# Writing an attention value product in four parts, where the next step reads them, with one copy for four

**Trace summary.** The page is one execution under the profiler, slowest core; times in us unless marked ns, Lnnn a source line. Parts: engine busy times, 40 slices in busy tenths (PEclk is TensorE's granted clock), DMA queues, the critical chain, the costliest instruction groups (busy, mean ns, idle before and its releaser), DMA issues. The chain is left out here.

```text
span 604.2 us, 14686 instructions; the slowest of 8 cores (597.9 to 604.2 us)
## 1 busy us (share of the span) xinstructions
PE 489.8 (81%) x5794; PEld 338.6 (56%) x5794; DVE 397.6 (66%) x892; ACT 317.6 (53%) x671; POOL 184.2 (30%) x168
## 2 busy tenths in 40 slices
PE   4797368887653699999999899999999765599996
PEld 2695036665541357666567566565565542367874
DVE  2765566687435646887887967867867447946673
ACT  2553123555531547668668678778778434153432
POOL 1440123222000614424425415325235035302330
PEclk9899667899855769999999999999999957799998
DMA  8901430000005321142033034024001015178700
GB/s 223 282 28 18 109 116 6 15 10 19 2 0 196 130 78 37 26 143 87 22 116 117 18 100 138 15 74 167 15 16 38 3 45 164 52 227 203 215 1 10
DMA packets 29268, 49.58 MB, mean 82 GB/s; under 512 B 4752, under 2 KB 22032, under 8 KB 28304
## 3 DMA queue, kind: packets, MB, share of 16 engines
q1 hardware_dynamic: 28928, 48.52, 27.3%
q10 hardware_dynamic: 272, 0.13, 0.1%
HBM read 35.82 MB, written 6.42 MB: 70 GB/s over the span
## 5 line engine op out<-in xcount | busy, mean ns | idle before, releaser
L973 POOL TENSOR_TENSOR s_cs<-s_cs,s_sn 128x512 f32<-128x512 f32 x56 | 70.6, 1271 | 199.0 <-DVE s_sn L1041 199.0
L687 PE MATMUL psum<-s_wqkv,s_ya 128*128 128x512 f32 x168 | 93.4, 658 | 20.3 <-DMA s_wqkv<-in_l_wqkv 16.7
L982 POOL TENSOR_TENSOR s_qn<-s_cs,s_rn 128x512 f32<-128x512 f32 x52 | 54.3, 1053 | 33.5 <-DVE s_rn L1059 33.4
L869 ACT ACTIVATE s_sq<-psum 128x512 f32<-128x512 f32 x56 | 33.4, 597 | 57.8 <-PE psum L687 57.3
L687 PEld LDWEIGHTS psum<-s_wqkv,s_ya 128*128 128x128 f32 x168 | 27.7, 202 | 48.8 <-DVE s_sn L1041 23.4
L1037 DVE TENSOR_TENSOR s_cs<-psum,s_tab 128x512 f32<-128x512 f32 x56 | 38.5, 687 | 24.6 <-ACT s_sq L869 24.3
L677 PE MATMUL psum<-pack_first,s_qn 128*128 128x128 f32 x224 | 38.0, 296 | 12.3 <-DVE s_qn L982 6.1
L959 ACT ACT_TABLE_LOAD x32 | 41.1, 1283 | 0.6
L925 ACT ACTIVATE s_va<-psum 64x256 f32<-64x256 f32 x96 | 36.4, 379 | 8.7 <-PE psum L687 7.5
L1052 DVE TENSOR_REDUCE s_ss<-s_sq 128x8 f32<-128x512 f32 x56 | 36.9, 679 | 4.3 <-ACT s_sq L869 3.8
L1041 DVE TENSOR_TENSOR s_sn<-psum,s_tab 128x512 f32<-128x512 f32 x56 | 38.1, 680 | 0.0
(11 more groups left out here) (396 smaller groups left out, 1166.3 us busy)
## 6 DMA issues: line engine op xcount, KB each, us to landing
s_wqkv<-in_l_wqkv SPq DMA_DIRECT2D x6, 1536.0 KB, 8.6
rel_d<-s_raw SPq DMA_DIRECT2D x8, 768.0 KB, 4.8
s_vb<-s_va SPq DMA_DIRECT2D x72, 65.0 KB, 2.0
s_rel<-rel_d SPq DMA_DIRECT2D x8, 512.0 KB, 6.3
s_w<-in_l_w SPq DMA_DIRECT2D x8, 384.0 KB, 8.5
s_wo<-in_l_wo SPq DMA_DIRECT2D x6, 512.0 KB, 8.4
s_expert_weights<-in_l_wg SPq DMA_DIRECT2D x8, 192.0 KB, 5.9
s_expert_weights<-in_l_wu SPq DMA_DIRECT2D x8, 192.0 KB, 6.0
```

Of the source, the lines that this page charges most:

```text
L687: pe.matmul(wide_bank(kind, u), ya[:, tile(s)], wqkv[:, (s // 2) % 2, cols(i * U + g, BANK)], start=True, stop=True).then_inc(sem(done), 1)
L869: act.activation(sq[:, kind, :], wide_bank(("q", "k")[kind], u), ACT.Square).then_inc(sem(("q_squared", "k_squared")[kind]), 1)
L973: engine.tensor_tensor(cs[:, kind, u % 3, :], cs[:, kind, u % 3, :], sn[:, kind, u % 2, :], ALU.add).then_inc(sem(("q_sum", "k_sum")[kind] ...
L982: engine.tensor_tensor(qn[:, kind, u % 2, :].rearrange("p (h d) -> p h d", h=8), cs[:, kind, u % 3, :].rearrange("p (h d) -> p h d", h=8), ...
```

**Starting point.**

- Median of 3 runs: 605.47 us (603.69 to 610.19)
- The profiled execution's own time: 605.98 us
- Its span (slowest core, 4; others 597.9 to 602.0): 604.2 us
- Level 2's stretch, 220 to 460 us: PE / DVE / ACT / POOL busy: 230.00 / 182.96 / 174.19 / 93.74 us
- Granted TensorE clock there: 1.00
- Whole span: PE / DVE / ACT / POOL busy: 489.8 / 397.6 / 317.6 / 184.2 us

**Task.**

```python
for i in range(6):
    h = shift_tokens(x)
    q, k, v = split(h @ Wqkv[i])           # 256 tokens x (3 * 16 * 64)
    q, k = rotary(l2norm(q) * qs), rotary(l2norm(k) * ks)
    attn = softmax(mask(q @ look(k).T * 8))    # 32 queries x 64 keys per window
    x = (attn @ look(v)) @ Wo[i] + x
    x = ffn(shift_tokens(x)) + x
```

**Patch.** In level 2, the one value product of 128 tokens by 512 columns becomes four of 64 tokens by 256 columns: for each half of the tokens (`c`) and each parity of heads (`e`). Its output goes to partitions 64e to 64e+63 and columns 256c to 256c+255 of the same bank, the order in which the weighing reads. ScalarE then copies the whole bank with one instruction, as level 1 did already, in place of four that moved 64 partitions by 256 columns each.

```diff
+            def project_values(u):
+
+                s, g = divmod(u, U)
+                wide_free("v", u)
+                at, weights = wide_bank("v", u), wqkv[:, (s // 2) % 2, cols(2 * U + g, BANK)]
+                for c in range(2):
+                    for e in range(2):
+                        heads_of_e = weights.rearrange("p (j e d) -> p e j d", j=4, e=2)[:, e, :, :]
+                        mm = pe.matmul(at[DH * e:DH * e + DH, cols(c, BANK // 2)],
+                                       ya[:, bass.ds(s % 2 * P + DH * c, DH)], heads_of_e,
+                                       start=True, stop=True, skip_group_check=True)
+                mm.then_inc(sem("v_in"), 1)
...
-                "v": lambda u: project(u, 2, "v", "v_in"), "turn_q": turn_q, "turn_k": turn_k, "scores": scores,
+                "v": project_values if narrow else lambda u: project(u, 2, "v", "v_in"), "turn_q": turn_q, "turn_k": turn_k, "scores": scores,
...
                 src = wide_bank("v", u)
-                if not narrow:
-                    act.activation(va[:, r, :].rearrange("p (h d) -> p h d", h=8)[:, :, 0:DH],
-                                   src.rearrange("p (h d) -> p h d", h=8), ACT.Copy).then_inc(sem("v"), 1)
-                    return
-                for c in range(2):
-                    for e in range(2):
-                        last = act.activation(
-                            va[DH * e:DH * e + DH, r, :].rearrange("p (c j d) -> p c j d", c=2, j=4)[:, c, :, 0:DH],
-                            src[DH * c:DH * c + DH, :].rearrange("p (j e d) -> p e j d", j=4, e=2)[:, e, :, :],
-                            ACT.Copy)
-                last.then_inc(sem("v"), 1)
+                act.activation(va[:, r, :].rearrange("p (h d) -> p h d", h=8)[:, :, 0:DH],
+                               src.rearrange("p (h d) -> p h d", h=8), ACT.Copy).then_inc(sem("v"), 1)
```

**Forecast.** It took level 2 as bound by a chain passing between PE, DVE and ACT, none of them free. The copy's 2.4 to 5.4 us saving and a neutral product made 605.5 less about 4: 601.5 us, range 596.5 to 606.5.

**Effect.** The edit cost 0.67% of the run time.

| | before | after |
|---|---|---|
| Median | 604.47 us | 609.1 us |
| Ratio of after to before, 95% interval | | 1.0067 (1.005 to 1.0083) |
| Profiled execution's own time, span of its slowest core | 605.98, 604.2 us | 608.77, 605.7 us |
| 220 to 460 us: PE / DVE / ACT / POOL busy | 230.00 / 182.96 / 174.19 / 93.74 | 231.50 / 181.86 / 154.89 / 93.07 us |
| Ten stage intervals of level 2 (see below), median of the 8 cores | 231.42 us | 234.15 us |

The kernel became slower by 0.5 to 0.83%, 3.0 to 5.0 us. ScalarE lost 19.3 us of work in that stretch of 240 us, and the chain grew.

A forecast was written before the change was run, and what follows sets the result against it.

The forecast's parts named there:

- the wide copy: ScalarE's value copy in level 2: one 128x512 copy of 592 ns for four totalling 1.55 us, 0.96 us less per unit.
- the parts run side by side: On TensorE, the four value parts overlap in different column halves of the array, keeping the product at 0.98 us.
- That they would run one after another: Four wide parts not overlapping on TensorE: 0.9 us more per value product, about 622 us; slower by over 1% had 0.12.
- the square of the second unit's q, and after it VectorE's rotation: After the first unit's copy, ScalarE's square starts at most 0.66 us earlier; VectorE's 0.45 us wait shrinks, winning 0.2 to 0.45.
- I count the product as neutral, 0.98 us as before: TensorE's four-part value product in level 2 adds no time, staying at 0.98 us despite twice the columns.
- The rows that I took as proof that parts overlap: Level 1 profile rows: 128*64 pairs started 10 ns apart and lasted 0.32 us each, taken as running side by side.
- the 0.2 to 0.45 us reach the chain in every one of twelve stages: In level 2, the saving after the first unit's copy shortens each of twelve stages, 2.4 to 5.4 us in all.

**Why the prediction was wrong.**

I forecast 601.5 us, 4 us faster; the kernel took 609.1 us for 604.47, 0.67% slower.

The main cause: the weights of a product are not loaded behind a running product of another form, and the split value product has another form than its neighbours. In four parts it has the form 128*64 (64 columns of TensorE's array), and what stands next to it is 128*128. That cost 3.86 us in ten stages, and the shorter copy gave back 1.13. Before, the value product's weights were loaded 0.39 us after the four preceding transposes had started, while they ran (they last 0.66); in four parts the load waits until 0.59 us, and the first matmul, at 0.50 before, waits with it. The same happens at the other edge, to the weights of the following q: they load at 1.34 us before and 1.60 after, again together with their matmul. So TensorE comes 0.26 us later to what follows, in a stretch where it has hardly an idle moment (busy 230 of 240 us before). It is so throughout: of 1624 weight loads before and 2008 after that follow a matmul of another form, on all eight cores, none begins more than 0.073 us before such a matmul's recorded end, while 98% of the loads that follow a matmul of their own form begin earlier than that before its end, by up to 0.61 us at full clock. The Trainium skill, page TensorEngine Tiling (Array Packing), section Key Properties, says that a change of the tiling mode, not just of the tile, drains TensorE. By that rule each value product pays at both of its edges, and the traces agree, with 0.26 us in all at the first value product.

Four runs take it apart. The measure is the sum of ten consecutive stages of level 2 at full clock (from the squaring that each stage does once on ScalarE to the same one in the next), 231.42 us before and 234.15 after:

- With the short copy alone, the product in one piece and the values left unordered: 230.29 us (-1.13), the kernel 605.03 us against 606.04 of before in the same rounds, ratio 0.9959 (0.9923 to 0.9994).
- With the four parts alone and four copies: 234.64 us (+3.22), the kernel 610.36 us, ratio 1.0075.
- With the product in two parts of 64 tokens by 512 columns, again unordered, so that only the form differed from the first run: 234.06 us, 3.77 more than the copy alone; the kernel 607.66 us, ratio 1.0031. Half the number of parts, and reading the layer's weights straight through instead of every second head, change nothing in the stages.
- With q and k next to the value products in the 128*64 form as well: 233.77 us, less than after the change, though twice as many products were split; the kernel 607.04 us, ratio 1.0034. The late load moved to where the form changed.

The spans go the same way. Averaged over all cores and the runs that the ratios use, the span changed by -1.7, +3.4, +2.7 and +1.5 us in these four, from 599.2 us before in the same rounds.

Point by point:

- Right: the wide copy took 598 ns for the 1.55 us of four (592 forecast).
- Right: the parts run side by side. Four parts of 256 columns, twice the columns in all, took 1.08 us from first to last, near the 0.99 of the product in one piece (half of 1.98), and not 0.9 us more. That they would run one after another, for which I had given 622 us, did not come.
- Right as far as it went: the square of the second unit's q, and after it VectorE's rotation, came earlier, by 0.29 us in the stage looked at, within the 0.2 to 0.45 that I gave.
- Wrong, the failing step: "I count the product as neutral, 0.98 us as before". I took the time of a product by itself and left out its edges with the products around it. That term is +3.86 us in ten stages (234.15 less 230.29), where I had put nothing. Each of a stage's two value products makes TensorE late: in the seventh stage by 0.25 us behind the first and by 0.58 behind both, and the stage is 0.58 longer than with the short copy alone. In the first, 0.62 us behind both became 0.26, as TensorE had been waiting 0.67 us for ScalarE after them. The rows that I took as proof that parts overlap came from the middle of a run of products of one form, and could not show an edge.
- Wrong as well: I let the 0.2 to 0.45 us reach the chain in every one of twelve stages, 2.4 to 5.4 us. With the copy alone, ten stages gave 1.13: between 0.19 and 0.37 us in four of them and practically nothing in six. In the first stage VectorE reaches the update of the stream behind k's rotation whatever the copy does (22.15 us after the start of the interval with the short copy, 22.14 before); in the seventh it had waited 0.46 us for TensorE's output product, and there the copy counts.

The sum of the ten stages is -1.13 + 3.86 = +2.73 us. The kernel lost 3.0 to 5.0 us, so 0.3 to 2.3 us lie elsewhere, and what they are stays open. The interval behind the ten did not grow (18.75 us on most cores after, and on half of them before). The first stage runs partly at a lower granted clock (0.68 from 195 to 220 us on the slowest core after, 0.69 before), and there cores differ by more than the effect. That the form, and not the number of parts or the copy, brings the loss is shown by runs; that it does so through the late weight loads is read from the starts of loads, which no run changed by themselves.

**What to carry to other kernels.**

Price a split product with its neighbours: look in the timeline at where the weight load of each product starts against the end of the one before it, and expect that head start to be lost (here 0.26 us for a product with its two edges) wherever 128*128 and 128*64 products alternate. If a layout calls for split products, try them side by side with others of the same form; here that gave back 0.38 of 3.86 us. A saving on an engine that is not the busiest should be followed to the next in-order engine in more than one stage; here the first and the seventh gave different answers.

**What the runs showed of the hardware.**

- Two 128*64 products of 512 columns, and four of 256, cost the same to 0.01 us (2.56 and 2.57 us over the same stretch): here the number of parts was free, and so was taking 64 of every 128 columns of the weights `wqkv`, which are the moving operand.
- One value product in the 128*64 form costs 0.26 us more than in 128*128. Between neighbours of the other form, its first matmul starts 0.09 us later (0.59 for 0.50); the next product starts 1.02 us after it with a change of form between them, and 0.91 with none.
- No weight load began more than 0.073 us before the recorded end of a matmul of another form, in 1624 such loads before and 2008 after, while 98% of the loads behind a matmul of their own form began earlier than that, up to 0.61 us before its end at full clock.
- At full clock nearly every stage repeats within 0.02 us on most cores, with a few outliers of 0.2 us and more (3.9 us once, on one core of the run with split neighbours), while the slowest core of a run, which is the metric, moves by several us (604.0 to 609.2 us in 18 of the 20 runs after the change). Effects of 0.2 us per stage are read from intervals in the trace, not from medians.
